# Matmuls cut into column tiles of 32, row transfers merged, and a new table of slots

### Which function is being tuned?

```python
    x = x + _L0_conv_ref(_gn(x), ...)
    x = x + _L1_conv_ref(_gn(x), ...)

    # in _L1_conv_ref
    qkv = xf @ w_qkv.T + b_qkv
    k9 = jnp.concatenate([kp[:, :, i:i + nh, j:j + nw] for i in range(3) for j in range(3)], axis=4)
    v9 = jnp.concatenate([vp[:, :, i:i + nh, j:j + nw] for i in range(3) for j in range(3)], axis=4)
    attn = jnp.einsum('bhxyqd,bhxykd->bhxyqk', q * scale, k9)
    attn = jnp.where(vmask[None, None, :, :, None, :], attn, neg)
    attn = jax.nn.softmax(attn, axis=-1)
    out = jnp.einsum('bhxyqk,bhxykd->bhxyqd', attn, v9)
    out = out @ w_proj.T + b_proj
```

### Which lines change?

Every matmul but the transposes is cut along its stationary columns into pieces of at most 32. The three bf16 parts lie in one tensor, and one transfer fills three, two or one blocks of 16 rows: q takes parts h, m, l in rows, k the same part repeated. The order of the row blocks changes with it, from the pairs hh, hm, hl, mh, mm, lh to hh, mh, lh, hm, mm, hl. All three tables are new.

```diff
-Q_PARTS = "hhhmml"
-K_PARTS = "hmlhmh"
-ROWS_QK = D * len(Q_PARTS)
+ROW_BLOCKS = [(0, 3, 0), (48, 2, 1), (80, 1, 2)]
+ROWS_QK = D * 6
+LOADS_HEAD = 2 * len(ROW_BLOCKS)
...
+TILE = 32
...
         @block.tensor
         def _(pe):
             def mm(o, lhsT, rhs, start=True, stop=True):
-                return nc.tensor.matmul(o, lhsT, rhs, start=start, stop=stop, skip_group_check=True)
+
+                m = lhsT.shape[-1]
+                for c in range(0, m, TILE):
+                    part = slice(c, min(c + TILE, m))
+                    last = nc.tensor.matmul(o[part, :], lhsT[:, part], rhs, start=start, stop=stop, skip_group_check=True)
+                return last
...
                 for j in range(HG):
-                    for r in range(len(Q_PARTS)):
-                        rows = slice(D * r, D * r + D)
-                        sp.dma_start(q_rows[rows, g * HG + j, :], part[Q_PARTS[r]][D * j:D * j + D, :]).then_inc(s_rows[j], 16)
-                        sp.dma_start(k_rows[rows, g * HG + j, :], part[K_PARTS[r]][64 + D * j:64 + D * j + D, :]).then_inc(s_rows[j], 16)
+                    q_from, k_from = slice(D * j, D * j + D), slice(64 + D * j, 64 + D * j + D)
+                    for row, n, k_part in ROW_BLOCKS:
+                        rows = slice(row, row + n * D)
+                        q_src = split[q_from, 0:n, :]
+                        k_src = split[k_from, k_part, :].unsqueeze(1).to_broadcast([D, n, HW])
+                        sp.dma_start(q_rows[rows, g * HG + j, :], q_src).then_inc(s_rows[j], 16)
+                        sp.dma_start(k_rows[rows, g * HG + j, :], k_src).then_inc(s_rows[j], 16)
...
 MAX_AT = {
     0: [
-        0, 0, 0, 0, 0, 0, 0, 0, 0, 0, 0, 0, 3, 3, 0, 2, 3, 0, 0, 3,
-        0, 1, 0, 3, 0, 3, 3, 3, 3, 2, 1, 2, 1, 3, 3, 2, 2, 1, 2, 2,
-        1, 2, 1, 2, 0, 3, 0, 3, 3, 0, 1, 0, 2, 1, 0, 1, 0, 0, 1, 1,
-        2, 0, 1, 2, 0, 0, 3, 0, 3, 0, 0, 0, 0, 0, 0, 0, 0, 0, 0, 0,
+        0, 0, 0, 0, 0, 0, 0, 0, 0, 0, 0, 3, 2, 3, 2, 2, 3, 1, 2, 1,
+        1, 3, 2, 2, 2, 2, 2, 1, 3, 3, 2, 3, 2, 1, 1, 2, 0, 3, 2, 3,
+        3, 0, 0, 2, 0, 2, 1, 0, 1, 2, 0, 0, 1, 1, 2, 0, 1, 0, 1, 0,
+        0, 0, 1, 0, 2, 1, 0, 1, 0, 0, 3, 0, 0, 0, 0, 0, 0, 0, 0, 0,
     ],
...
 OUT_AT = {
-    0: [(1, 3), (1, 2), (0, 3), (2,), (1,), (2, 3), (0,), (1, 2), (1,), (3,), (3,), (3,), (2,), (1,), (1, 3), (1,), (3,), (3,), (3,), (1,)],
...
+    0: [(1, 2), (1, 2), (0, 2, 3), (0, 2), (0, 1, 2), (0, 2), (2, 3), (2, 3), (1, 3), (2, 3), (1, 3), (0,), (0, 1), (0, 1), (1, 2), (1, 3), (3,), (2,), (3,), (0, 1)],
...
```

More of the change, by code:

```diff
@@ L151 @@
     0: {
[L152 to L170, removed]
-    },
-    1: {
[L173 to L186, removed]
+        "NP": [0.6, 3, 3.7, 5, 5.5, 15.7],
@@ new lines @@
+        "P2": [20.5, 25.1],
+        "XN0": [10.5, 10.9, 10.9],
+        "PN": [9.5],
+        "F": [11.1, 13.3, 15, 16.2, 21, 23.7],
+        "A": [10, 18.6],
+        "DYN": [24.5],
+        "COPY": [27.8],
+        "N0": [28.3, 28.7, 30.2, 43.1, 43.3, 46.3],
+        "Y": [27.5, 28.3],
+        "O": [29.9, 31.1, 32.2, 34.1, 38.8, 39, 41.7, 43.1],
+        "ST1": [32.5, 33.1, 39.3, 42.2, 44.1, 46.3],
+        "N1": [57.6, 58.4, 58.6, 62.8, 70.4, 72],
+        "GM1": [49],
+        "GV1": [53.8],
@@ new lines @@
+        "XN1": [54.3, 61.9, 67],
+        "QK0": [59.7, 62.7, 65.2, 68.7, 71.3, 74.3],
+        "PLACE": [70.8],
+        "MT": [72.7],
+    },
+    1: {
+        "NP": [2, 2.7, 6.2, 6.9, 9.5, 21.7],
+        "V": [1.1, 3.3, 5.5, 7.1, 20.6],
+        "N0": [26.6, 27.9, 32, 33.8, 37.8, 54.5],
+        "QK1": [27.5, 33, 39.6, 52.8, 55.9, 64.1],
+        "QM": [37.1, 44, 53, 59, 71.2, 73.9],
+        "P0": [57.8, 60.1],
+        "N1": [57.4, 58.8, 61.4, 61.4, 64.4, 65.9],
+        "ST0": [36.3, 43.1, 51, 71.4, 71.9, 72.5],
+        "PLACE": [69.2],
+        "P1": [67.8, 72],
+        "PM": [69.3, 79.3, 79.4],
+        "MT": [70.3],
+        "GM0": [77.6],
+        "GV0": [79.3],
@@ L203 @@
 OUT_AT = {
-    0: [(1, 3), (1, 2), (0, 3), (2,), (1,), (2, 3), (0,), (1, 2), (1,), (3,), (3,), (3,), (2,), (1,), (1, 3), (1,), (3,), (3,), (3,), (1,)],
-    1: [(3,), (1,), (1, 3), (1,), (1, 2), (2,), (0, 2), (1, 3), (1, 2), (0,), (1,), (1,), (2,), (2,), (3,), (3,), (3,), (1, 3), (1, 3), (1,)],
+    0: [(1, 2), (1, 2), (0, 2, 3), (0, 2), (0, 1, 2), (0, 2), (2, 3), (2, 3), (1, 3), (2, 3), (1, 3), (0,), (0, 1), (0, 1), (1, 2), (1, 3), (3,), (2,), (3,), (0, 1)],
+    1: [(0,), (0, 2), (0, 2, 3), (0, 2), (1, 3), (1,), (1, 3), (0, 3), (0, 2, 3), (0, 2), (0, 2, 3), (1, 2), (0, 2), (0,), (1, 3), (1,), (0, 2, 3), (1, 3), (1, 3), (1,)],
 }
@@ L324, in build @@
         k_rows = sb("k_rows", [128, HEADS, HW], BF16)
-        split_h = sb("split_h", [128, HW], BF16)
-        split_m = sb("split_m", [128, HW], BF16)
-        split_l = sb("split_l", [128, HW], BF16)
+        split = sb("split", [128, 3, HW], BF16)
+        split_h, split_m, split_l = split[:, 0, :], split[:, 1, :], split[:, 2, :]
         rest = [sb(f"rest{n}", [128, CHUNK]) for n in range(2)]
@@ L501, in load_rows @@
                     sp.wait_ge(s_sc, n_read)
-                part = {"h": split_h, "m": split_m, "l": split_l}
                 for j in range(HG):
-                    for r in range(len(Q_PARTS)):
-                        rows = slice(D * r, D * r + D)
-                        sp.dma_start(q_rows[rows, g * HG + j, :], part[Q_PARTS[r]][D * j:D * j + D, :]).then_inc(s_rows[j], 16)
-                        sp.dma_start(k_rows[rows, g * HG + j, :], part[K_PARTS[r]][64 + D * j:64 + D * j + D, :]).then_inc(s_rows[j], 16)
+                    q_from, k_from = slice(D * j, D * j + D), slice(64 + D * j, 64 + D * j + D)
[5 more added lines that the diff above has]
+                        sp.dma_start(k_rows[rows, g * HG + j, :], k_src).then_inc(s_rows[j], 16)
             def load_max(u, g):
@@ L764, in max_step @@
                 if n % (N_MAX // HG) == 0:
-                    pe.wait_ge(s_rows[j], 16 * 2 * len(Q_PARTS) * (u + 1))
+                    pe.wait_ge(s_rows[j], 16 * LOADS_HEAD * (u + 1))
                 if n >= MAX_BANKS:
@@ L901, in piece @@
                     for j in range(HG):
-                        act.wait_ge(s_rows[j], 16 * 2 * len(Q_PARTS) * unit_of(p, g, a))
+                        act.wait_ge(s_rows[j], 16 * LOADS_HEAD * unit_of(p, g, a))
                 if kind == "V" and p[2] == 0 and part != "first":
```

### What did one profiled run look like?

The page is one execution under the profiler, slowest core; times in us unless marked ns, Lnnn a source line. Parts: engine busy times, 40 slices in busy tenths (PEclk is TensorE's granted clock), DMA queues, the critical chain, the costliest instruction groups (busy, mean ns, idle before and its releaser), DMA issues.

```text
span 4977.6 us, 124660 instructions
## 1 busy us (share of the span) xinstructions
PE 4586.1 (92%) x50182; PEld 2420.5 (49%) x50182; DVE 3793.3 (76%) x8391; ACT 3219.1 (65%) x6689; POOL 1167.5 (23%) x1484
## 2 busy tenths in 40 slices
PE   5899999999999999999999999999999999999998
PEld 2354545444545544555444554545454455455443
DVE  3777877877877877877877778778778778778774
ACT  1466666666666666666667666666666676666675
POOL 1222222222222222222222222222222222222220
PEclk9999999999999999999999999999999999999999
DMA  2244343343342343343443433443433433434421
GB/s 45 49 84 74 61 81 57 68 85 70 64 81 52 73 85 62 70 69 62 79 83 62 71 63 62 84 76 62 78 56 68 85 68 66 67 60 79 84 51 36
DMA packets 185392, 340.39 MB, mean 68 GB/s; under 512 B 69376, under 2 KB 119168, under 8 KB 180720
## 3 DMA queue, kind: packets, MB, share of 16 engines
q1 hardware_dynamic: 184816, 332.42, 37.0%
HBM read 38.85 MB, written 37.75 MB: 15 GB/s over the span
## 4 chain that ended last, share of the span: by engine, by line
PE 42%; SPq 27%; DVE 17%; issue 4%; DMA 4%; ACT 3%; POOL 3%; ACTq 0%; POOLq 0%; DVEq 0%
SPq L506 14%; SPq L507 13%; PE misc L682 12%; PE mxp L682 11%; PE score L682 9%; DVE max_pair L1114 5%; PE acc_a L682 5%; PE acc_b L682 4%; DMA k_rows<-split_h 3%; DVE rest L1079 2%; DVE xn L1032 2%; DVE max_side L1114 2%; DVE max_set L1114 2%; POOL split_l L629 2%; ACT split_h L918 1%
## 5 line engine op out<-in xcount | busy, mean ns | idle before, releaser
L952 ACT ACTIVATE probs<-score 128x512 f32<-128x512 f32 (+2 forms) x5120 | 2550.6, 532 | 936.2 <-PE score L682 894.8
L1114 DVE TENSOR_REDUCE max_pair<-mxp 128x1 f32<-128x384 f32 (+1 forms) x3840 | 1975.8, 572 | 804.5 <-PE mxp L682 798.7
L682 PE MATMUL score<-q_rows,k_rows 104*128 104x256 bf16 (+3 forms) x9216 | 1715.7, 273 | 140.4 <-ACT probs L952 118.7
L682 PE MATMUL mxp<-k_rows,q_rows 96*128 96x384 bf16 (+3 forms) x10752 | 1440.4, 278 | 107.4 <-DMA k_rows<-split_h 86.8
L682 PEld LDWEIGHTS score<-q_rows,k_rows 104*128 104x128 bf16 x9216 | 713.2, 99 | 1164.2 <-ACT probs L952 578.3
L682 PE MATMUL acc_a<-probs,v_tok 128*17 128x256 f32 (+4 forms) x15360 | 986.6, 340 | 3.5 <-DVE turned L1135 1.5
L682 PEld LDWEIGHTS mxp<-k_rows,q_rows 96*128 96x128 bf16 (+1 forms) x10752 | 683.6, 105 | 501.3 <-DVE max_pair L1114 142.4
L682 PE MATMUL acc_b<-probs,v_tok 128*17 128x256 f32 (+2 forms) x8704 | 530.9, 316 | 0.3 <-ACT probs L952 0.3
L629 POOL TENSOR_TENSOR split_l<-rest,split_m 128x384 bf16<-128x384 f32 x384 | 353.4, 927 | 665.6 <-DVE split_m L1082 407.9
L682 PEld LDWEIGHTS acc_a<-probs,v_tok 128*17 128x17 f32 x15360 | 333.5, 96 | 336.9 <-issue 224.4
L918 ACT ACTIVATE split_h<-misc,qk_b 128x384 bf16<-128x384 f32 x384 | 223.0, 581 | 336.7 <-PE misc L682 166.8
(11 more groups left out here) (78 smaller groups left out, 3118.4 us busy)
## 6 DMA issues: line engine op xcount, KB each, us to landing
q_rows<-split_h SPq DMA_DIRECT2D x768, 72.0 KB, 2.6
k_rows<-split_h SPq DMA_DIRECT2D x768, 72.0 KB, 2.6
x_in<-in_x SPq DMA_DIRECT2D x32, 1152.0 KB, 6.6
k_rows<-split_m SPq DMA_DIRECT2D x512, 72.0 KB, 2.6
q_rows<-split_m SPq DMA_DIRECT2D x512, 72.0 KB, 2.6
out<-x_old SPq DMA_DIRECT2D x96, 384.0 KB, 2.3
v_tok<-v_tok SPq DMA_DIRECT2D x256, 102.0 KB, 5.0
k_rows<-split_l SPq DMA_DIRECT2D x256, 72.0 KB, 2.6
```

What stands on the lines that cost most here:

```text
L682: return nc.tensor.matmul(o, lhsT, rhs, start=start, stop=stop, skip_group_check=True)
L952: nc.scalar.activation(probs[s % 2][:, j, 0:w], score[n % 2][:, 0:w], ACT.Exp).then_inc(s_ex, 1)
L1114: nc.vector.tensor_reduce(dst, src, AX.X, ALU.max, negate=True).then_inc(s_mr, 1)
```

### How long did it take before?

| | us | share of the span |
|---|---|---|
| profiled execution, its own time | 4979.36 | |
| its span | 4977.6 | |
| TensorE matmul busy (50182 matmuls) | 4586.1 | 92% |
| TensorE weight loads busy | 2420.5 | 49% |
| VectorE busy | 3793.3 | 76% |
| ScalarE busy | 3219.1 | 65% |
| GpSimd busy | 1167.5 | 23% |

### Faster or slower?

Faster: a run takes 7.8% less time than it did.

The changed kernel takes 4592.82 us (median of 4 runs, 4586.08 to 4597.23) against 4980.28 us for the kernel before, timed beside it: ratio 0.9224, interval 0.9203 to 0.9245. It is 387 us faster, and 193 us slower than the 4400 us that were forecast.

What follows compares the result with a forecast made beforehand. TensorE was taken to bound the kernel, busy 4586.1 of 4977.6 us. Taking 600 us off for switches (4377) and 50 for row transfers, and giving back 70, it predicted 4400 us, range 4130 to 4760.

Steps and rivals of the forecast that it cites:

- Row transfers overlap TensorE, so I count 50 us.: Row transfers, 27% of the chain: halving their number lets maxima start earlier, but they overlap TensorE; 50 us gained.
- Changes of tile shape cost 0.10 us, and the cut removes them.: TensorE's switches between tile shapes: roughly 100 a unit at 0.10 us, 640 us; with every such tile 32 wide they cost nothing.
- These 600 us come off the time.: TensorE's switches: of 640 us, less where bursts touch, 600 come off the kernel's time, 4977 - 600 = 4377 us.
- The new table should only fit the freed time.: The new table: it should only fit the time freed elsewhere; no gain of its own was counted.
- The way to slower: Narrow TensorE matmuls costing 63 ns like 64-wide ones; even at 50 ns some 107,000 take 5350 us; chance of slower 0.16.
- the give-back of 70 us: Loss set against the gains: about 57,000 more matmuls with weight loads, and VectorE's little slack at 3793 us; 70 us.

### Why was the prediction right in direction and range, and wrong in its parts?

**The main cause.** The kernel became faster by 387 us (4980.28 to 4592.82), and the halved number of row transfers is what made most of it: with that part alone the kernel took 4676 us, 307 us less. With the same merged layout cut into as many transfers as before it took 4972 us. Most of the 48 small transfers held SyncE's queue for 0.59 us, all of them for 32.9 us in each unit of work; 24 larger ones hold it for 24.5 us. Two kinds of work stood behind that queue. TensorE's matmuls for the next row maxima waited for their rows, 86.8 us in all. And ScalarE could not write the next bf16 parts before the old ones were copied; it waited 159.2 us in 31 waits, and TensorE's score matmuls 103 us for the exponentials behind them. With the transfers merged the issue of transfers fell from 27% to 2% of the chain of waits, TensorE's idle time by 202 us, and its mean granted clock rose from 0.977 to 0.999: before, 213 us of its matmul time ran at 1.2 GHz, then 3 us. The clock could give back at most half of that, 105 us, and TensorE's busy time fell by 99.5. The two together are the 301 us by which the profiled span fell.

**"Row transfers overlap TensorE, so I count 50 us."** This is the step that failed most: 307 us measured. The chain of waits had shown the issue of transfers at 27%, and the prediction set it aside because TensorE was busy at 92%. But busy time says how much there is to do and the chain what the end waited for; 27% of 4977 us is 1344 us, and a quarter of it (24.5 instead of 32.9 us) is 343. That estimate, made afterwards, is near the measured 307, but it isn't what happened: the issue of transfers left the chain almost wholly, and other work took its place. What the chain rightly said is that this was not a matter of 50 us.

**"Changes of tile shape cost 0.10 us, and the cut removes them."** The mechanism was right: 0.096 to 0.099 us before, nothing after. The count was not: 6400 were taken from the tables, as two for each output burst and for each side step (24 of a unit's 84 steps of maxima, with 64-wide tiles). The whole trace of before has 4314. Most side steps follow one another: the 64-wide maxima stand in 570 groups, not 1536. Of the 4314, 128 stand at the transposes and stay, so some 410 us could go instead of 600.

**"These 600 us come off the time."** This failed altogether for the tiles alone: the kernel with 32-wide tiles and nothing else took 5120 us, 137 us more, though TensorE's busy time fell by 196 us. It waited longer for rows and exponentials (pauses over 0.3 us summed to 663 us instead of 322) and ran more of its work at 1.2 GHz (mean granted clock 0.944 instead of 0.977). With the merged transfers beside it the cut gave 30 us (4676 to 4646), while TensorE's busy time fell by 247: the freed time went into waits, with VectorE's maxima first in the chain. The new tables gave another 53 us (4646 to 4593).

**"The new table should only fit the freed time."** In that order it is worth 53 us, more than the tiles' own 30, and alone it costs 435 us, with 6250 changes of shape instead of 3973 (221 us at 0.097 us each). The table cuts the outputs into more bursts, 77 for two units instead of 53, so it fits tiles of one shape better. It is not shown that it pays only with them: it was never run with merged transfers and wide tiles.

**The way to slower, narrow matmuls limited by issue at 50 to 63 ns.** It did not happen: score blocks of 128 columns, cut into four, take 0.015 us a matmul in the trace after (median), and of 256 columns 0.028. The 63 ns of the 64-wide maxima were mostly the streaming of their own 192 columns (80 ns for two side by side) and the end of the last matmul: until the next group started they took 0.69 us and not 0.76, with a change of shape in it.

The measured time lies in the forecast range by luck, because two errors went opposite ways: the transfers brought 257 us more than counted, the switches and the give-back of 70 us together 450 us less (530 counted net, some 80 measured for tiles and tables on top of the merged transfers). These shares hold for that order of the parts alone; tiles and tables together without the merged transfers were not run.

### What carries over to other kernels?

Where the chain of waits gives a large share to the issue of transfers, count the issues: fewer and larger ones shortened the chain here though the bytes stayed and the busiest engine was at 92%. Look also at who waits to overwrite what is being copied, and not only at who waits for the copy: here that was the larger of the two waits. Cheaper matmuls on an engine that already waited for others made this kernel slower, with longer pauses and a lower clock. So remove the wait first, then the work, and set the order of work anew for what then binds. For a part that removes a small cost many times, count the times in the trace, not in the source.

### What did the runs show of the hardware?

- A change between tile shapes on TensorE costs 0.096 to 0.099 us (medians), about the same from 128 to 64 columns, from 128 to 32 and from 64 to 32. Within 32-wide tiles a change of operand, of type, or between 17 and 32 active columns costs nothing: the step is -0.017 to -0.006 us in the most frequent changes of the changed kernel. It can be below zero, as the matmuls of a set of four start up to 0.04 us apart.
- TensorE's clock: in three kernels the mean was lower with more pauses, 0.999 with 103 us of pauses over 0.3 us, 0.977 with 322, 0.944 with 663. It is not the pauses' sum alone: with tiles and the merged transfers 337 us went with 0.987, and with the new tables alone 460 us with 0.940.
- The issue of a 72 KB transfer between two places in the core's SBUF held SyncE's queue for 0.59 us (median). Size alone doesn't set it: with merged transfers those of 216 KB held it for 0.59 to 0.60 us, those of 144 KB right behind them for 1.40 and 1.53, the last ones of 72 KB for 0.60 and 0.79 (medians). Whether the long ones stand behind the bytes of the 216 KB ones was not tested; the rate in the unit shown was 141 KB per us.
- 57,000 more matmuls, each with its weight load, cost TensorE no busy time: 4390.6 us with them, 4586.1 without, on the same tables and transfers. Four 32-wide score matmuls of 256 columns, side by side, take 0.12 us until the next group, against 0.107 us in which 256 columns stream at 2.4 GHz.
